# An expert FFN's down product as a split fp32r product, with eight row buffers and moved weight splits

## The diff under test

The down product becomes a split product as well. For every block ACT rounds its expert's down weights (128x1024) to fp32r, DVE makes the rest, and the two lie side by side in `wd_parts`. The transposed gated product is rounded by ACT, and DVE makes its rest. TensorE multiplies the high part with both weight parts at once (512 columns, four matmuls), and the low part with the high weights (256 columns, four matmuls). The two halves of the PSUM result are scaled by ACT and joined by DVE, one step later than before. ACT takes over the copy of the transposed rows from DVE; the transposes of the rows come before those of the gated product. There are eight row buffers, and the loop bodies hold eight blocks. `silu` and `gu` have one buffer each instead of two. In the drain the splits of gate and up weights stand at other places: `gate_high(0)`, `gate_low(0)` to `gate_low(3)` earlier, `up_low(0)` behind the tables.

```diff
-XBUF = 4
+XBUF = 8
...
@@ scalar, the drain @@
                 exp(n("exp7"), 7)
+                if s.i is None and s.offset == NB - 1 + 4:
+                    gate_high(0)
                 query(n("a_q"))
...
                 if s.i is None and s.offset == NB - 1 + 4:
-                    gate_high(0)
                     gate_high(1)
                     gate_high(2)
...
@@ scalar, the FFN @@
+            def ffn(n_x, n_g, n_d, n_y):
+                if n_d.there:
+                    column = act.value_load(exp_tab[0:1, bass.ds(n_d.index, 1)], min_val=0, max_val=(NE - 1) * 2 * FF)
+                    if n_d.i is None and n_d.offset == 0:
+
+                        act.wait_ge(down_w_in, 16 * PARTS)
+                    if n_d.has(1):
+                        act.wait_ge(f_y.sem, f_y.of(n_d.back(1)))
+                    act.copy(wd_parts[:, :, 0], wd_all[:, bass.ds(column, 2 * FF)].rearrange("p (k d) -> p k d", k=4)
+                             ).then_inc(f_wh.sem, 1)
+                if n_y.there:
+                    act.wait_ge(f_y.sem, f_y.of(n_y))
+                    act.wait_ge(f_wrow.sem, f_wrow.of(n_y))
+                    if n_y.has(2):
+                        act.wait_ge(added.sems[n_y.back(2).par], added.of(n_y.back(2)))
+                    act.activation(ysb[:, n_y.par % 2], ps_y[n_y.par % 2][:, 0:D], ACT.Copy, scale=wrow[:, 0:1]
+                                   ).then_inc(f_y0.sem, 1)
                 if n_g.there:
                     act.wait_ge(f_g.sem, f_g.of(n_g))
...
+                    act.activation(silu[:], ps_g[n_g.par % 2], ACT.Silu).then_inc(f_silu.sem, 1)
+                if n_x.there:
+                    act.wait_ge(f_tx.sem, f_tx.of(n_x))
...
+                    act.copy(xb_T[:, n_x.par % 2, 0].rearrange("p c t -> p (c t)"), ps_tx[:, 0:2 * P]).then_inc(f_xh.sem, 1)
+                if n_d.there:
+                    act.wait_ge(f_tg.sem, f_tg.of(n_d))
+                    act.copy(gu_T[:, 0].rearrange("p a t -> p (a t)"), ps_tg).then_inc(f_guT.sem, 1)
+
+            act.wait_ge(tables_ready, 3)
+            ffn_steps(act, ffn, 0, 1, 2, 3)
...
@@ vector, the drain @@
                 add_decayed(n("hf"))
-                if s.i is None and s.offset == NB - 1 + 6:
-                    up_low(0)
...
                 reciprocal(n("gsum2"), 1)
+                if s.i is None and s.offset == NB - 1 + 5:
+                    gate_low(3)
...
                 take_ranks(n("ranks"))
+                if s.i is None and s.offset == NB - 1 + 4:
+                    gate_low(0)
+                    gate_low(1)
                 new_info(n("info"))
-                if s.i is None and s.offset == NB - 1 + 5:
-                    gate_low(3)
...
                 cumulate(n("cum"))
+                if s.i is None and s.offset == NB - 1 + 4:
+                    gate_low(2)
...
                 cumulate_info(n("hs"))
-                if s.i is None and s.offset == NB - 1 + 4:
-                    gate_low(0)
-                    gate_low(1)
-                    gate_low(2)
...
@@ vector, the FFN @@
+            up_low(0)
             up_low(1)
             up_low(2)
-            def ffn(n_x, n_g, n_d):
+            def ffn(n_x, n_g, n_d, n_y):
+                if n_d.there:
+                    column = v.value_load(exp_tab[0:1, bass.ds(n_d.index, 1)], min_val=0, max_val=(NE - 1) * 2 * FF)
+                    v.wait_ge(f_wh.sem, f_wh.of(n_d))
+                    tt(wd_parts[:, :, 1], wd_all[:, bass.ds(column, 2 * FF)].rearrange("p (k d) -> p k d", k=4),
+                       wd_parts[:, :, 0].bitcast(F32), ALU.subtract).then_inc(f_wl.sem, 1)
+                if n_y.there:
+                    v.wait_ge(f_y0.sem, f_y0.of(n_y))
+                    v.scalar_tensor_tensor(out=ysb[:, n_y.par % 2], in0=ps_y[n_y.par % 2][:, D:2 * D], scalar=wrow[:, 0:1],
+                                           in1=ysb[:, n_y.par % 2], op0=ALU.mult, op1=ALU.add).then_inc(f_out.sem, 1)
                 if n_x.there:
...
-                    v.tensor_copy(high, ps_tx[:, 0:2 * P]).then_inc(f_xh.sem, 1)
-                    v.wait_ge(f_xh.sem, f_xh.of(n_x))
                     tt(low, ps_tx[:, 0:2 * P], high.bitcast(F32), ALU.subtract).then_inc(f_xT.sem, 1)
...
+                if n_d.there:
+                    v.wait_ge(f_guT.sem, f_guT.of(n_d))
+                    tt(gu_T[:, 1].rearrange("p a t -> p (a t)"), ps_tg,
+                       gu_T[:, 0].rearrange("p a t -> p (a t)").bitcast(F32), ALU.subtract).then_inc(f_guL.sem, 1)
...
@@ tensor, the FFN @@
-                        last = pe_.matmul(ps_y[n_d.par % 2][:, 0:D], gu_T[:, k], wd_all[:, bass.ds(down_at + k * D, D)],
-                                          start=(k == 0), stop=(k == 3))
+                        pe_.matmul(ps_y[n_d.par % 2][:, 0:2 * D], gu_T[:, 0, k], wd_parts[:, k].rearrange("p x d -> p (x d)"),
+                                   start=(k == 0), stop=False)
+                    pe_.wait_ge(f_guL.sem, f_guL.of(n_d))
+                    for k in range(4):
+                        last = pe_.matmul(ps_y[n_d.par % 2][:, 0:D], gu_T[:, 1, k], wd_parts[:, k, 0],
+                                          start=False, stop=(k == 3))
                     last.then_inc(f_y.sem, 1)
```

More of the change, by code:

```diff
@@ L46 @@
 SMALL_AT = {name: (sum(list(SMALL_SIZES.values())[:n]), size) for n, (name, size) in enumerate(SMALL_SIZES.items())}
-LATE_WORDS = XBUF * ROW + 4 * D + 4 * FF
+LATE_WORDS = XBUF * ROW + 4 * D + 2 * FF + 2 * D + 4 * 2 * D
 MID_WORDS = NE * 2 * FF + LATE_WORDS
@@ L200, in build @@
         wu_high = sb("wu_high", [P, NE * 2 * FF], F32R)
-        gu_T, ysb = sb("gu_T", [P, 4, P]), sb("ysb", [P, 2, D])
+        gu_T = sb("gu_T", [P, 2, 4, P], F32R)
         wd_all = sb("wd_all", [P, NE * 4 * D])
+        wd_parts = sb("wd_parts", [P, 4, 2, D], F32R)
+        ysb = sb("ysb", [P, 2, D])
         xb_T = sb("xb_T", [P, 2, 2, 2, P], F32R)
         xb = sb("xb", [P, XBUF, ROW])
-        silu, gu = sb("silu", [P, 2, FF]), sb("gu", [P, 2, FF])
+        silu, gu = sb("silu", [P, FF]), sb("gu", [P, FF])
         def over(mem):
@@ L383, in build @@
         ends_ready = sem("ends_ready")
-        f_w = sem("f_w")
+        f_w, f_wrow = sem("f_w"), event("f_wrow")
         pads_made = sem("pads_made")
@@ L387, in build @@
         f_tx, f_g, f_u, f_tg, f_y = (event(f"f_{n}") for n in ("tx", "g", "u", "tg", "y"))
+        f_guL, f_y0, f_wh, f_wl = (event(f"f_{n}") for n in ("guL", "y0", "wh", "wl"))
         f_xh, f_xT, f_silu, f_gu, f_guT, f_out = (event(f"f_{n}") for n in ("xh", "xT", "silu", "gu", "guT", "out"))
@@ L928, in ffn @@
                 if n_g.there:
                     act.wait_ge(f_g.sem, f_g.of(n_g))
[L930 to L934, removed]
+                    if n_g.has(1):
+                        act.wait_ge(f_gu.sem, f_gu.of(n_g.back(1)))
+                    act.activation(silu[:], ps_g[n_g.par % 2], ACT.Silu).then_inc(f_silu.sem, 1)
@@ new lines, in ffn @@
+                if n_x.there:
+                    act.wait_ge(f_tx.sem, f_tx.of(n_x))
+                    if n_x.has(2):
+                        act.wait_ge(f_u.sem, f_u.of(n_x.back(2)))
+                    act.copy(xb_T[:, n_x.par % 2, 0].rearrange("p c t -> p (c t)"), ps_tx[:, 0:2 * P]).then_inc(f_xh.sem, 1)
+                if n_d.there:
+                    act.wait_ge(f_tg.sem, f_tg.of(n_d))
+                    act.copy(gu_T[:, 0].rearrange("p a t -> p (a t)"), ps_tg).then_inc(f_guT.sem, 1)
@@ L1260, in _ @@
             v.tensor_copy(blk_e[:], ps_job[0][:, NBLK:2 * NBLK]).then_inc(tables_ready, 1)
+            up_low(0)
             up_low(1)
             up_low(2)
-            def ffn(n_x, n_g, n_d):
+            def ffn(n_x, n_g, n_d, n_y):
[8 more added lines that the diff above has]
+                                           in1=ysb[:, n_y.par % 2], op0=ALU.mult, op1=ALU.add).then_inc(f_out.sem, 1)
                 if n_x.there:
-                    v.wait_ge(f_tx.sem, f_tx.of(n_x))
-                    if n_x.has(2):
-                        v.wait_ge(f_u.sem, f_u.of(n_x.back(2)))
+                    v.wait_ge(f_xh.sem, f_xh.of(n_x))
                     high, low = (xb_T[:, n_x.par % 2, part].rearrange("p c t -> p (c t)") for part in range(2))
-                    v.tensor_copy(high, ps_tx[:, 0:2 * P]).then_inc(f_xh.sem, 1)
-                    v.wait_ge(f_xh.sem, f_xh.of(n_x))
                     tt(low, ps_tx[:, 0:2 * P], high.bitcast(F32), ALU.subtract).then_inc(f_xT.sem, 1)
@@ L1276, in ffn @@
                     v.wait_ge(f_u.sem, f_u.of(n_g))
-                    if n_g.has(2):
-                        v.wait_ge(f_tg.sem, f_tg.of(n_g.back(2)))
-                    tt(gu[:, n_g.par % 2], silu[:, n_g.par % 2], ps_u[n_g.par % 2], ALU.mult).then_inc(f_gu.sem, 1)
+                    if n_g.has(1):
+                        v.wait_ge(f_tg.sem, f_tg.of(n_g.back(1)))
+                    tt(gu[:], silu[:], ps_u[n_g.par % 2], ALU.mult).then_inc(f_gu.sem, 1)
```

(29 more changed lines are left out.)

## The program it belongs to

```python
x = x + attn(cond(x, cond_1024))
h = cond2(x, cond_1024)                      # 8192 tokens x 256
probs = softmax(h @ gate_w); topk_w, topk_idx = top_k(probs, 2)
for e in range(8):
    g = silu(h @ gate_proj_w[e])             # 256 -> 512
    u = h @ up_proj_w[e]                     # 256 -> 512
    y = g * u @ down_proj_w[e]               # 512 -> 256
    out = out + y * combine[:, e:e + 1]
x = x + out
```

## The kernel as it stood

| | |
|---|---|
| median of 3 runs | 1855.36 us (1855.26 to 1858.52) |
| the profiled execution | 1852.46 us, its span 1850.6 us |
| TensorE busy | 1662.9 us, 90% of the span |
| DVE, ACT, POOL busy | 1233.3, 938.8, 928.8 us |
| the FFN's blocks (1102 to 1841 us) | 739.0 us: TensorE busy 717.24, DVE 304.58, ACT 147.82, POOL 209.03 |
| the drain's last part (1060 to 1080 us) | TensorE busy 4.27 of 20 us, DVE 13.81, ACT 9.77 |

### Its profile

How to read it: one execution, slowest core, us unless ns; L and a number is a source line. 1 busy time by engine, 2 the same in 40 slices (tenths; PEclk the granted TensorE clock), 3 DMA queues, 4 the chain that set the end, 5 groups by cost and what they waited for, 6 DMA issues and landing times. The chain is left out here.

```text
span 1850.6 us, 38337 instructions
## 1 busy us (share of the span) xinstructions
PE 1662.9 (90%) x10530; PEld 1271.7 (69%) x10531; DVE 1233.3 (67%) x2778; ACT 938.8 (51%) x1538; POOL 928.8 (50%) x844
## 2 busy tenths in 40 slices
PE   3789898999999999999998629999999999999997
PEld 2457666667676666666666427777877777787776
DVE  3568899999999999999998654434444343434443
ACT  2467777777778787878786722121212212121221
POOL 4365767676767676767674332232222323232222
PEclk8799999999999999999999859999999999999999
DMA  5446454536363635454544142323323233332322
GB/s 168 103 115 167 111 142 102 145 97 149 99 148 100 147 100 141 105 136 115 127 118 149 41 169 41 50 50 50 52 50 50 50 50 50 49 53 50 49 50 41
DMA packets 144479, 174.75 MB, mean 94 GB/s; under 512 B 18096, under 2 KB 128944, under 8 KB 139440
## 3 DMA queue, kind: packets, MB, share of 16 engines
q1 hardware_dynamic: 118128, 137.94, 29.5%
q0 software_dynamic: 25728, 35.67, 11.0%
q10 hardware_dynamic: 576, 0.56, 0.1%
HBM read 102.98 MB, written 70.59 MB: 94 GB/s over the span
## 5 line engine op out<-in xcount | busy, mean ns | idle before, releaser
L701 POOL DMA_INDIRECT out_rows<-ysb,xb x136 | 212.0, 1559 | 538.3 <-DVE ysb L1294 510.9
L927 ACT COPY gu_T<-ps_sm 128x512 f32<-128x512 f32 x136 | 79.9, 587 | 585.5 <-PE ps_sm L1546 585.5
L971 DVE TENSOR_REDUCE mx<-ps_sm 128x2 f32<-128x512 f32 x512 | 330.6, 676 | 30.0 <-PE ps_sm L1389 28.8
L1269 DVE CAST xb_T<-ps_sm 128x256 fp32r<-128x256 f32 x136 | 57.7, 424 | 421.7 <-PE ps_sm L1564 421.7
L741 ACT ACTIVATE att_mem<-ps_st 128x1024 f32<-128x1024 f32 x256 | 262.6, 1039 | 71.9 <-PE ps_st L1370 71.2
L1574 PE MATMUL ps_job<-wd_all,gu_T 128*128 x1088 | 257.2, 379 | 0.8 <-ACT gu_T L927 0.8
L1537 PE MATMUL ps_st<-wg_high,xb_T 128*128 x544 | 215.2, 436 | 20.2 <-issue 17.7
L1389 PE MATMUL ps_sm<-scores_mem 96*128 96x256 bf16 x1024 | 183.5, 281 | 32.8 <-DVE mx L971 16.8
L1574 PEld LDWEIGHTS ps_job<-wd_all,gu_T 128*128 128x128 f32 x1088 | 196.0, 190 | 22.1 <-issue 1.0
L1555 PE MATMUL ps_st<-wu_high,xb_T 128*128 x544 | 203.7, 415 | 0.0
L596 POOL TENSOR_TENSOR mid_mem<-stage_mem 128x512 f32<-128x512 f32 x64 | 81.2, 1268 | 234.3 <-ACT stage_mem L728 230.0
(11 more groups left out here) (155 smaller groups left out, 3267.3 us busy)
## 6 DMA issues: line engine op xcount, KB each, us to landing
scores_mem<-k_parts SPq DMA_DIRECT2D x384, 64.0 KB, 4.4
xb<-sorted_rows SPq DMA_DIRECT2D x136, 136.0 KB, 2.1
k_parts<-stage_mem SPq DMA_DIRECT2D x32, 384.0 KB, 2.8
q_parts<-stage_mem SPq DMA_DIRECT2D x32, 384.0 KB, 3.1
scores_mem<-q_parts SPq DMA_DIRECT2D x32, 384.0 KB, 4.5
stage_mem<-in_xT SPq DMA_DIRECT2D x32, 256.0 KB, 5.0
scores_mem<-q_parts SPq DMA_DIRECT2D x32, 256.0 KB, 5.3
mid_mem<-in_xT SPq DMA_DIRECT2D x32, 256.0 KB, 4.9
```

Source lines behind the costliest of these rows:

```text
L701: pool.indirect_dma_start(out=out, out_offset=bass.IndirectOffsetOnAxis(ap=xb[:, n.par, ROW_ID:ROW_ID + 1].bitcast(U32), axis=0), in_=ysb[ ...
L971: v.tensor_reduce(mx[:, :, h], ps_sm[h % 2][:], AX.X, ALU.max).then_inc(v_max.sem, 1)
```

## Forecast, written ahead of the run

The prediction took the FFN blocks to be bound by TensorE's stream. Savings of 34, 9, 12 and 5 us summed to 60, giving 1795 us; 5 added for new waits made 1800 us, range 1784 to 1830.

## Measured

The kernel now needs 2.7% less time.

The changed kernel took 1805.98 us (median of 4 runs, 1802.75 to 1811.72) where the kernel before took 1855.46: ratio 0.9733 (95% interval 0.9706 to 0.976), 49.5 us shorter. A second set on another chip gave 1802.94 us, ratio 0.9721 (0.9703 to 0.9738). The profiled execution has a span of 1803.7 us.

A forecast was written before the change was run, and what follows sets the result against it.

The forecast's parts named there:

- TensorE's own work in the down product: FFN blocks: split product takes 4 x 0.23 + 4 x 0.12 = 1.40 us instead of 1.65, 34 us over 136 blocks.
- The slack of DVE and ACT: FFN blocks: both engines' added weight work fits a period near 4.95 us; chain ends 3.9 us after down product, needed at 4.4.
- new waits: Whole kernel: an allowance of 5 us added to the forecast time of 1795 us.
- The strongest way to slower: FFN blocks: hand-overs cost 0.2 to 0.3 us more each, TensorE waits for DVE every block, 1870 us; slower given 0.05.
- The loop's turns: FFN loop: turns fall from 33 to 16 at 0.54 us each, saving 9 us.
- The eight buffers: FFN row loads: they run ahead, removing 50 waits that sum to 15.9 us, of which 12 are counted.
- The drain: Drain before the FFN: gate splits taking DVE 6.67 us move into its earlier idle time, giving back about 5 us.
- DVE's price for the weights' rest: FFN blocks: DVE takes about 1.15 us per block for the weights, half of 2.24 for twice the columns.

## Afterwards

### Why the prediction was right in its time and wrong in one step

The kernel was forecast at 1800 us (1784 to 1830), 55 us shorter; it took 1805.98, 49.5 us shorter. The main cause is that the expert FFN's blocks follow each other faster: the mean time per block fell from 5.39 us (727.9 us over 135 blocks) to 5.07, which is 44.1 of the 49.5 us, and the drain before them is 5 us shorter in the traces. Taken apart by separate kernels, the gain is: longer loop bodies 6.4 us (1847.28 against 1853.68 with them alone), eight row buffers 19.2 us (1828.04 with both), the split down product about 19 us (1810.1 us with everything but the moved splits: its ratio of 0.9754 against 0.9857; from the first to the last down product 683.8 us against 703.0), the moved splits 5 to 7 us. **So a little over half of the gain comes from loops and buffers, and the split down product, which gives the change its name, brought 19 us of the 34 forecast for it. The rest was lost to a wait of TensorE for DVE.**

- **TensorE's own work in the down product: right.** Forecast were four matmuls at 0.23 us and four at 0.12, 1.40 us. The high product takes 0.91 us, the low one 0.47 where nothing waits, 1.38 together. The forecast saving of 0.25 us a block was there to be had: with DVE's join of the two halves moved out of the way, and the same work on every engine, the time from the first to the last down product is 666.2 us, 36.8 less than the 703.0 of the kernel before with the same loops and buffers, or 0.27 us a block.
- **The slack of DVE and ACT: the step that failed.** The forecast said that ACT's copy and DVE's rests would end 3.9 us after the down product, that TensorE needed them at 4.4, and so that both engines fit; 5 us were set aside for all new waits. The length of the chain was right: it ends about 4.0 us after the down product (4.48 after the start of the low product, which takes 0.47). The 4.4 was wrong. It was the time at which the low matmuls want the data, but TensorE's queue takes that wait in program order, and behind it stand the low matmuls, the load of the next expert's offset into a register, and the gate product. The load starts 0.15 us after the end of DVE's subtraction, and the gate product 1.08 to 1.15 us after that end, however early the low matmuls are done, and so the chain sets the period at 5.01 us, where TensorE's own stream takes 4.87 (measured with the join moved). Moving only DVE's join out of that chain made the kernel 1789.26 us (from the first to the last down product 17.6 us shorter); adding 0.45 us of DVE's work to the chain made it 1835.67 us (30.8 us longer). With the register load and the register-held addresses gone (the weights of expert 0 in every block), 1.10 us became 0.81, TensorE's stream was the bound in every block, and the blocks took 33.4 us less. No kernel took out the load alone; in the trace it and its range check fill 0.74 of the 1.10 us, counted from the end of the subtraction.
- **The strongest way to slower: the right wait for the wrong reason.** The forecast named as its chief risk that each hand-over between ACT and DVE would cost 0.2 to 0.3 us more than counted, so that TensorE waits for DVE in every block, at 5.6 us a block and 1870 us. TensorE does wait for DVE, but not for that reason: the chain took about 4.0 us, near the 3.9 that were counted, and the gate product stood behind the wait. And one round of the chain passes two blocks, so that each extra 0.1 us on it costs 0.05 a block.
- **The loop's turns: nearly right.** 9 us were forecast from 17 fewer turns; 6.4 were measured with the longer loop alone. The waits at the turns fell by more (17.7 to 9.3 us), but with four buffers the waits for rows grew from 15.9 to 27.2 us.
- **The eight buffers: right cause, too small.** 12 us were forecast, from 50 waits that sum to 15.9; 19.2 were measured (18.3 from the first to the last down product). The 15.9 was read with the short loop; with the long one the same waits were 27.2 us, and it is these that the buffers took away. And the buffers are more than that: the changed kernel with four of them, and loops of four, took 2234.92 us, 8.25 us a block, as the row loads then wait for an addition that comes one step later.
- **The drain: right size, with a cost left out.** 5 us were forecast; 5.0 is read from the traces and 7.2 from the times. DVE's idle time was not free: the two splits put into it slowed GpSimd's work beside them from 1.28 to 3.31 us for 512 columns, and were slowed themselves from 2.2 to 3.3 us each.
- **DVE's price for the weights' rest: 1.226 us, forecast 1.15.** The forecast took about half the time of twice the columns, which leaves out what every instruction pays once (two of 1.226 us are 2.45, and twice the columns in one took 2.22, 6.67 us for three). The Trainium skill, "VectorE: DVE Perf Modes", in the section on the TRN2 errata, gives (N+151)/0.96 ns for an fp32 tensor_tensor of N columns, an estimated 1224 ns for 1024. By that rule, the trace agrees. As it lies on the chain above, the 0.08 us cost an estimated 0.04 a block.

The terms forecast were 34 us for the down product, 9 for the turns, 12 for the buffers and 5 for the drain, less 5 for new waits. Their sum came near the result partly by luck: the down product fell short by 15 us, 10 more than had been set aside, and the buffers gave 7 more.

### What to carry to other kernels

A wait for late data also holds back what stands behind it in the engine's queue: count the slack up to the first instruction behind the wait that has a latency of its own, such as a register load, and not up to the use of the data. The same work in another order is then worth a trial: DVE's join behind the subtraction instead of ahead of it made the changed kernel 1789.26 us, the fastest here that leaves nothing out. A wait that the page calls "issue" on a busy engine deserves a look at which other engine's instruction it keeps a fixed distance from. When a stage is added to a pipeline, check first how long its buffers are held: here one more step with the old four buffers (and loops of four) made the kernel 21% slower instead of 2.7% faster.

### What the runs showed of the hardware

- On TensorE, loading an offset into a register from `exp_tab` took 0.30 us, and 0.59 with its range check; the gate product started 0.35 us after that. The load started 0.15 us after the subtraction that ended the wait ahead of it in program order, before the low matmuls that stand between the two had started.
- At a loop's turn, the gate product came 1.6 instead of 1.1 us after DVE's subtraction; with fixed weights no turn could be seen in TensorE's stream at all (0.47 us from the low product to the gate product in every block).
- The changed kernel with four buffers waited up to 4.5 us for rows, and after such waits TensorE's granted clock was at the lower of its two levels, 1.2 instead of 2.4 GHz: after a wait of 3.90 us it was 0.53 from 1400 to 1404 us, and 1.00 from 1404 to 1410, and the matmuls of 512 columns came 0.43 us apart instead of 0.23. The kernel's mean clock is 0.886, the changed kernel's 0.969. So a part of the 8.25 us a block is the clock, and not the wait itself; how large a part was not measured.

```profile
1397.63 0.69 PE L1560 MATMUL ps_sm<-small_sb,xb 128*128 128x128 f32 x2 [3.90 <-DMA xb<-sorted_rows]
```

```profile
1200.00:1400.00 200.00, 150.23 (x633) 121.37 (x632) 86.60 (x170) 68.66 (x122) 37.40 (x24) 0.82 0.21 33
1400.00:1404.00 4.00, 4.00 (x14) 3.23 (x13) 1.51 (x4) 0.00 (x0) 0.00 (x0) 0.53 0.13 35
1404.00:1410.00 6.00, 5.37 (x29) 4.42 (x29) 3.44 (x7) 3.65 (x7) 1.56 (x1) 1.00 0.00 0
```

(The first fence is the timeline of that kernel, the second its busy time by stretches: stretch, its length, busy us of PE, PEld, DVE, ACT and POOL with counts, granted clock, DMA share, GB/s.)
